# TensorE transposes of the identity in five layer norms and a time mix, on one core

## The diff under test

In each norm without `x_load`, TensorE first transposes the 128x128 identity 28 times into the last of the four banks; in the norm with `twice` it does so 90 times, after the first square root. In the time mix it does so 40 times ahead of the projections, into bank 7. Nothing reads these results, and the banks are written again before they are read. The time mix is given the identity as an argument.

```diff
@@ -138,6 +138,11 @@
             @block.tensor
             def _(pe):
+                if x_load is None:
+                    if twice:
+                        pe.wait_ge(s_sd, 1)
+                    for _ in range(90 if twice else 28):
+                        pe.transpose(psT[3][:, 0:P], ident[:, :], ident[:, :])
                 for g in range(4):
@@ -1464,7 +1469,7 @@
-def time_mix(nc, sems, X, xT, w, cols, s_w):
+def time_mix(nc, sems, X, xT, ident, w, cols, s_w):
@@ -1496,6 +1501,8 @@
             @block.tensor
             def _(pe):
+                for _ in range(40):
+                    pe.transpose(bank[7][:, 0:P], ident[:, :], ident[:, :])
                 for g in range(12):
@@ -1737,7 +1744,7 @@
-            time_mix(nc, sems, X, xT, w, col, s_w)
+            time_mix(nc, sems, X, xT, ident, w, col, s_w)
```

## The computation

```python
x = x + _L0_xattn_ref(_layernorm(x, axis=-1), ctx_512, ...)   # 16 batches against 1601 latents
x = x + _L0_attn_ref(_layernorm(x, axis=-1), ...)             # 16 heads of 16
x = x + _L0_ffn_ref(_layernorm(x, axis=-1), ...)              # 16 experts, top 4
x = x + _L1_xattn_ref(_layernorm(x, axis=-1), ctx_512, ...)   # 16 heads of 16
x = x + _L1_attn_ref(_layernorm(x, axis=-1), ...)             # time mix, with a norm of its own
x = x + _L1_ffn_ref(_layernorm(x, axis=-1), ...)              # 64 experts, top 8

# inside _L1_attn_ref
x = _layer_norm(hidden_state, ln_w, ln_b)
sx = concatenate([zeros, x[:, :-1, :]], axis=1)
xk = sx + mix_k * (x - sx);  xv = sx + mix_v * (x - sx);  xr = sx + mix_r * (x - sx)
r = sigmoid(xr @ Wr.T);  k = xk @ Wk.T;  v = xv @ Wv.T
wkv = scan over time of k, v, time_decay, current_token_weight
out = hidden_state + (r * wkv) @ Wo.T
```

## The kernel as it stood

| what | value |
|---|---|
| median of 3 runs | 1569.2 us (1568.0 to 1570.99) |
| the profiled execution's own time | 1574.26 us |
| its span | 1571.3 us |
| PE busy | 1370.9 us (87%) |
| DVE busy | 910.0 us (58%) |
| ACT busy | 695.3 us (44%) |
| POOL busy | 880.9 us (56%) |
| mean granted TensorE clock | 0.934 |

### One profiled run, no edit

One profiled execution on the slowest core, in us unless ns is written; L12 is line 12 of the kernel. 1 busy time (PEld: TensorE's weight loads), 2 busy tenths in 40 slices (PEclk: granted clock), 3 DMA queues, 4 the chain that ended last, 5 costly groups with the idle time before them and its releaser, 6 DMA issues. The chain is left out here.

```text
span 1571.3 us, 21311 instructions
## 1 busy us (share of the span) xinstructions
PE 1370.9 (87%) x7256; PEld 986.4 (63%) x7256; DVE 910.0 (58%) x1675; ACT 695.3 (44%) x1318; POOL 880.9 (56%) x620
## 2 busy tenths in 40 slices
PE   6699999999999999987657999987646379999998
PEld 6466666666666666664235888863432248888886
DVE  4667766776667777515984333346868953333333
ACT  1466666665666666502113333333326133333332
POOL 2198888887888888633413555536300015555553
PEclk8699999999999999988888999998878669999999
DMA  8000000000000000000003333410000024433441
GB/s 257 11 11 11 11 11 12 12 11 13 12 12 12 11 12 1 0 1 27 0 1 88 110 117 117 115 43 10 1 28 0 1 62 117 113 104 110 117 110 60
DMA packets 48991, 73.67 MB, mean 47 GB/s; under 512 B 29629, under 2 KB 31933, under 8 KB 48481
## 3 DMA queue, kind: packets, MB, share of 16 engines
q1 hardware_dynamic: 48896, 72.47, 16.4%
HBM read 71.07 MB, written 1.38 MB: 46 GB/s over the span
## 5 line engine op out<-in xcount | busy, mean ns | idle before, releaser
L706 DVE TENSOR_REDUCE la_nm<-la_psS 128x1 f32<-128x400 f32 (+1 forms) x512 | 282.0, 572 | 79.3 <-PE la_psS L465 56.2
L644 ACT ACTIVATE la_PT<-la_psE 128x512 f32<-128x512 f32 x384 | 228.5, 599 | 205.2 <-PE la_psE L489 192.2
L1247 POOL TENSOR_TENSOR f_hlo<-f_h,f_hhi 128x512 fp32r<-128x512 f32 x116 | 149.7, 1291 | 249.1 <-ACT f_hhi L1395 249.1
L1451 DVE TENSOR_TENSOR f_t<-f_psU,f_cw 128x512 f32<-128x512 f32 x116 | 80.2, 692 | 299.4 <-PE f_psU L1279 299.2
L537 POOL TENSOR_TENSOR la_PS<-la_PS,la_PT 128x1536 f32<-128x1536 f32 x64 | 221.3, 3458 | 7.1
L465 PE MATMUL la_psS<-la_KThi,la_Q 128*128 128x400 f32 (+1 forms) x512 | 190.2, 385 | 8.5 <-DVE la_Q L698 4.2
L1395 ACT ACTIVATE f_hhi<-f_h 128x512 fp32r<-128x512 f32 x116 | 73.4, 632 | 272.3 <-DVE f_h L1456 272.3
L488 PE MATMUL la_psE<-la_Q,la_KThi 128*128 128x512 f32 (+1 forms) x416 | 169.8, 408 | 4.3 <-issue 3.6
L501 PE MATMUL la_psV<-la_PT,KV 128*64 128x256 f32 x1536 | 171.2, 379 | 0.0
L533 POOL TENSOR_TENSOR la_PS<-la_PT 128x1536 f32<-128x1536 f32 x32 | 111.9, 3496 | 105.1 <-ACT la_PT L644 88.3
L489 PE MATMUL la_psE<-la_Qm,la_KTlo 128*128 128x512 f32 (+1 forms) x416 | 166.4, 400 | 0.0
(11 more groups left out here) (309 smaller groups left out, 2582.4 us busy)
## 6 DMA issues: line engine op xcount, KB each, us to landing
f_cw<-f_combine SPq DMA_DIRECT2D x88, 256.0 KB, 3.9
f_Wraw<-in_f_stream SPq DMA_DIRECT2D x58, 384.0 KB, 4.4
raw<-in_ctx SPq DMA_DIRECT2D x16, 384.0 KB
lw_wq<-in_wq SPq DMA_DIRECT2D x1, 2048.0 KB, 18.3
lw_wo<-in_woT SPq DMA_DIRECT2D x1, 2048.0 KB, 22.2
f_cw<-f_combine SPq DMA_DIRECT2D x4, 448.0 KB, 3.6
lw_wkcq<-in_wkcqT SPq DMA_DIRECT2D x1, 1536.0 KB, 12.6
f_cw<-f_combine SPq DMA_DIRECT2D x4, 384.0 KB, 3.8
```

The source lines that it names most:

```text
L644: act.activation(weights_of(qt, kt), psE[kt % 3][0:rows(kt), :], ACT.Exp).then_inc(s_ex, 1)
L706: dve.tensor_reduce(nm[:, k, c:c + 1], psS[c % 2][:, 0:min(b, KEYS) - a], AX.X, ALU.max).then_inc(s_mx, 1)
L1247: pool.tensor_tensor(hlo[blk][:, :], h[blk][:, :], hhi[blk][:, :].bitcast(F32), ALU.subtract).then_inc(s_hlo, 1)
```

## A guess before measuring

Where the change acts, VectorE's norm was taken to bound the kernel, then the first matmuls on its result. Terms summed to 11.3 us, less one for clocks that don't hold: 1559 us, range 1553.5 to 1566 (8 in 10).

## Timing with the edit

Change in run time: -0.28%.

The changed kernel took 1565.98 us (median of 15 runs, 1562.71 to 1567.64); the kernel before, timed beside it, 1569.8 us (1568.0 to 1574.39). The ratio is 0.9972, with a 95% interval of 0.9964 to 0.9979: 4.4 us faster by the ratio, 3.8 us by the two medians. The forecast of 1559 us promised 10.2 us against the 1569.2 us of before; the measured time lies at the upper edge of its range, 1553.5 to 1566 us.

A forecast was written before the change was run, and what follows sets the result against it.

The forecast's parts named there:

- 3.0 us ahead of the scan: Time mix: the scan, 7.2 us after the key projections, would start 4.1 after them; counted as 3.0 us.
- 0.5 for the norm: Norm with 90 transposes, ahead of the time mix: they start cold but fit roughly into a 16.12 us wait; 0.5 us.
- the clock rises some 4 us into the 90: Norm ahead of the time mix: condition for the 90 transposes, starting cold, to fit roughly into their wait of 16.12 us.
- should hold the clock: Norms with 28 transposes: 3.5 us of them at 2.4 GHz, begun soon after the idle starts, should keep the clock high.
- 2.6 us for the first attention: First attention: 0.9 us gained in the norm's transposes and 1.7 in the projections, 2.6 together.
- 3.2 for the cross attention: Cross attention, whose first key eviction waited 5.32 us: gains like the first attention's and a little more, 3.2 us.
- the fit of 3.5 us into a wait of 6.86: Norm ahead of the first attention: 28 transposes at half of 0.25 us each fit into TensorE's 6.86 us idle.
- the experts' norms, 2.0 us: Norms ahead of the two expert stages: gains of 1.5 and 0.5 us.
- The forecast's own doubt: Experts' norms: the router waits for a load, in which the clock may fall again.
- less 1.0: Whole kernel: one us discounted from the 11.3 us sum for clocks that don't hold.
- The rival: Added transposes stay at 1.2 GHz and overrun their waits, giving 1586 us; slower by over 0.2% was given 0.08.
- a forecast 1.5: Experts' norms: the larger of the two gains forecast there, 1.5 us beside 0.5.

The follow-up runs named there:

- the gaps filled: Changed kernel with 46 transposes for 28 in both head attentions' norms, plus more between and behind the norms' own transposes; 1562.65 us, 0.9953 to the kernel before.

## Afterwards

### Why the prediction was right and wrong

**Direction and cause were right.** Faster was forecast, through TensorE's clock: it falls to 1.2 GHz while VectorE computes a norm, and the matmuls behind pay. The measured ratio is 0.9972 (0.9964 to 0.9979), about 4 us (4.4 by the ratio, 3.8 by the medians), of a promised 10.2.

**Main cause of what was measured: the time mix, nearly alone.** With only the 90 transposes of its norm and the 40 ahead of its projections, the kernel was 3.8 us faster (1566.3 against 1570.09 us). The clock rises under the 90 and stays at 2.4 GHz from the norm's own transposes into the scan, whose start moves from 33.7 to 30.3 us after the norm's start. The terms forecast for it, 3.0 us ahead of the scan and 0.5 for the norm, were right in place and size: the scan now starts 4.4 us after the key projections instead of 7.2, and these 0.6 us earlier after the norm's start. That the clock rises some 4 us into the 90 was assumed without a row of before; it came out. Neither part gives the whole alone: the 90 gave 1.5 us and the 40 2.8, and with the 90 alone the granted clock was 0.50 again over the 6.5 us in which VectorE mixed.

**The step that failed: that 28 transposes, "begun soon after the idle starts", "should hold the clock".** This carried 2.6 us for the first attention and 3.2 for the cross attention, and with only the four times 28 the kernel was 0.6 us faster (1569.49 us; ratio 0.998 to 1.0001). The 28 run at 2.4 GHz, end after 3.25 us, and leave TensorE idle for 2.14 us; then come the norm's own transposes, which take 3.59 us because VectorE paces them. The granted clock fell in the midst of these, at some 725 us, and was back at 731.9, over the first projections. In another execution of the same program it didn't fall at all. The keys of the first attention started 16.73, 14.14, 16.75 and 16.63 us after the norm's start in four traces with the 28, and 15.1 to 16.9 us in five without. With 46 in place of 28, which cover the wait to its end, it was 14.15 us, and the kernel 6.1 us faster; with further transposes between and behind the norm's own 14.14 us and 7.4 us faster. In the four versions with 46 the clock stayed at 1.00 in all eight norms ahead of a head attention; with 28 at the start it fell during the norm's own transposes in six of eight. With the same 28 in two halves, 14 at the start and 14 behind the square root, so that they run into the norm's own transposes, it was 14.14 us too, and the kernel 7.7 us faster, though in the 16 experts' norm of that trace the clock fell under the second half. Held, the first attention gains 2.4 us (16.52 to 14.14) of the 2.6 that were forecast. That the fit of 3.5 us into a wait of 6.86 was read as cover for the wait was the mistake: what fits may still leave a hole.

**A term read from one trace: the cross attention.** Its 3.2 us came from a trace in which its keys started 22.68 us after the norm's start. A second trace of the kernel before has 20.46; three kernels without transposes in that norm have 20.11, 20.10 and 22.71. The mean of these five is 21.2, and 19.48 is reached when the clock is held. At most 1.7 us were there on average, and the 28 reached 20.46, 19.49, 20.46 and 20.46.

**A term that hardly shows: the experts' norms, 2.0 us.** With 28 ahead of them the stage of the 16 experts took 239.37 to 240.82 us in six traces and that of the 64 experts 318.72 to 320.11; without, 239.67 to 240.95 and 320.10 to 320.36, in six traces too. The means differ by 0.3 and 0.4 us, less than the spread. The forecast's own doubt, that the clock falls again while the router waits for its load, is what the trace shows: TensorE idled 4.16 us ahead of the router of the 16 experts (3.94 before), and the router's 12 matmuls, mostly at 1.2 GHz in both, took 4.3 us (4.1 before). With transposes in all waits of the first experts the clock was high through router and first expert, and the stage still took 239.16 us instead of 239.86: GpSimd, which prepares the first expert's weights (`f_Wlo`), releases that expert, and VectorE's combine weights (`f_cmb`) what follows. In a second trace of the changed kernel the 28 ran at 1.2 GHz for 6.16 us and ended behind the first normalised tile; that stage took 240.82 us, about the 240.95 of a trace without transposes there.

**The sum.** Forecast 2.6 + 3.2 + 3.0 + 0.5 + 2.0 less 1.0; measured by parts, as differences of medians, 3.8 for the time mix and 0.6 for the rest, against 3.8 and 4.3 for the whole in two measurements. By the ratios the parts are 4.1 and 1.6 us and the whole 4.4 and 4.2. So the parts add up within the noise, and no closer.

**The rival didn't come.** 1586 us would have needed transposes that stay at 1.2 GHz. Over 90 of them the granted clock was 0.50 for the first 4 us and 1.00 from then on (1165.6 to 1173.1 us), and they took 12.09 us. The Trainium skill, TensorE: Matmul & The Clock Gate, Part 4: PE-mode transpose, says that transposes don't engage the full clock. Here, with nothing but the kernel's fp32 transposes (`pe.transpose`) on TensorE, it rose, so the measurement decides against that sentence for these.

What stays open: how often the 28 hold the clock, and why the same program loses it in one execution and not in another. Four traces of the first attention (one held, three not) and a spread of 1562.6 to 1569.3 us are too few for a share.

### What to carry to other kernels

Work that is only there to keep the clock has to reach the work it is for: look for the idle between its end and the first useful matmul, not at whether it fits the wait. Read a clock's cost from several traces, since the same program shows its low stretch in different places. And ask what releases the work behind: where GpSimd and VectorE did, a TensorE at full clock gained 0.7 us of a forecast 1.5.

### What the runs showed that was not expected

- Work that only keeps the clock costs where the clock is low: the same 28 transposes took 3.25 us in one place and 6.16 in another, and with transposes between and behind the tiles of the last norm, most of them at 1.2 GHz, the last one there ended 10.5 us after the norm's start, where the norm's own had ended after 9.4.
- Executions of one program spread by several us: 1562.63 to 1569.32 us (11 times) with the 28, 1560.85 to 1564.75 (6 times) with the gaps filled, 1558.48 to 1567.14 (6 times) with the 28 halved. That a held clock narrows the spread is not shown. A part comes from elsewhere in the kernel: the last eight matmuls of the time mix took 1.99 us in some traces and 3.6 to 3.8 in others, with and without the transposes of the time mix.
- The length of an idle alone didn't decide. In one trace, with the 28 halved, the clock held over an idle of 2.17 us and the 14 transposes behind it ahead of the first attention, and fell under the 14 behind an idle of 2.16 us ahead of the 16 experts.
